# Attention over all keys: the next pair's scores ahead of the weighing in PE's order of odd items

## The diff under test

In the loop of PE the call of `score` goes from behind `weigh` to ahead of it. Both happen in the same turn only in odd turns; a turn without `score` is as it was.

```diff
             for i in range(items + LAG + 4):
                 if 0 <= i - LAG < items:
                     turn(i - LAG)
+                if i % 2 and i + 1 < items:
+                    score((i + 1) // 2)
                 if i >= LAG + 4:
                     weigh(*divmod(i - LAG - 4, 4))
-                if i % 2 and i + 1 < items:
-                    score((i + 1) // 2)
```

## The program it belongs to

```python
def _L1_attn_ref(x, w_qkv, b_qkv, w_out, b_out, w1_rpe, b1_rpe, w2_rpe, b2_rpe):
    ...
    q, k, v = (heads(q), heads(k), heads(v))              # B, 16, T, 8
    scores = jnp.einsum('bhtd,bhsd->bhts', q, k) / np.sqrt(D_HEAD)
    scores = scores + _rpe_bias(T, w1_rpe, b1_rpe, w2_rpe, b2_rpe)[None]
    attn = jax.nn.softmax(scores, axis=-1)
    out = jnp.einsum('bhts,bhsd->bhtd', attn, v)
    ...
    return out @ w_out + b_out
```

## The kernel as it stood

| | |
|---|---|
| time, median of 3 runs (lowest, highest) | 1361.89 us (1301.56, 1383.99) |
| profiled execution: its time, its span | 1299.6 us, 1297.8 us |
| this attention's items | about 525 to 674 us of the span |
| granted clock of TensorE, 536 to 656 us | 1.00 |
| busy, 596 to 626 us (30 us) | PE 30.00, VectorE 27.77, ScalarE 28.31 us |
| bias and maximum on VectorE, L1696 | 1220 ns, 80 times |
| exponential on ScalarE, L1670 | 1153 ns, 80 times |

### Its profile

How to read it: one execution, slowest core, us unless ns; L and a number is a source line. 1 busy time by engine, 2 the same in 40 slices (tenths; PEclk the granted TensorE clock), 3 DMA queues, 4 the chain that set the end, 5 groups by cost and what they waited for, 6 DMA issues and landing times. The chain is left out here.

```text
span 1297.8 us, 43214 instructions; the slowest of 8 cores (1290.5 to 1297.8 us)
## 1 busy us (share of the span) xinstructions
PE 1084.7 (84%) x16917; PEld 772.4 (60%) x16917; DVE 954.3 (74%) x2480; ACT 768.1 (59%) x1833; POOL 549.1 (42%) x907
## 2 busy tenths in 40 slices
PE   2837767789997823799995899999999999999985
PEld 1625656456655611466662567777777777777764
DVE  5169988767760485799973888888888988888851
ACT  1122422366664102699981687887888877887862
POOL 2123441011111011000002887887878878887840
PEclk9878869689987666799996999999999999999995
DMA  8355000000000003624303112122122122111100
GB/s 237 64 82 81 2 1 4 22 4 4 5 4 2 1 0 100 177 85 137 106 2 124 38 32 84 32 64 86 31 66 84 35 63 84 51 51 30 32 23 11
DMA packets 51398, 69.54 MB, mean 54 GB/s; under 512 B 12848, under 2 KB 43066, under 8 KB 50252
## 3 DMA queue, kind: packets, MB, share of 16 engines
q1 hardware_dynamic: 50884, 66.55, 18.8%
q10 hardware_dynamic: 312, 0.22, 0.1%
HBM read 46.58 MB, written 4.13 MB: 39 GB/s over the span
## 5 line engine op out<-in xcount | busy, mean ns | idle before, releaser
L894 POOL TENSOR_TENSOR w_turned<-w_tc,w_tsn 128x512 f32<-128x512 f32 x120 | 152.7, 1273 | 8.4 <-DVE w_tsn L769 8.2
L1407 ACT ACTIVATE a_prT<-a_psE 128x512 f32<-128x512 f32 (+1 forms) x192 | 100.9, 579 | 67.8 <-PE a_psE L1250 63.5
L518 PE MATMUL w_psQK<-w_wqkv,w_xsT 128*128 128x512 f32 x240 | 128.7, 619 | 10.0 <-DVE w_tsn L769 9.3
L691 ACT ACTIVATE w_pr<-w_psS,w_nmax 128x64 f32<-128x64 f32 x480 | 111.3, 315 | 42.2 <-DVE w_nmax L784 41.6
L922 POOL TENSOR_TENSOR w_qk<-w_turned,w_rn 128x512 f32<-128x512 f32 x120 | 128.0, 1066 | 8.0
L1696 DVE CUSTOM_DVE_ANT_0 c_z<-c_ps,c_bt 128x1024 f32<-128x1024 f32 x80 | 97.5, 1220 | 17.7 <-PE c_ps L1598 14.6
L1670 ACT ACTIVATE c_pr<-c_z,c_nmax 128x1024 f32<-128x1024 f32 x80 | 92.2, 1153 | 21.9 <-DVE c_nmax L1696 16.5
L766 DVE TENSOR_TENSOR w_tc<-w_psQK,w_rot 128x512 f32<-128x512 f32 x120 | 81.7, 681 | 15.2 <-ACT w_sq L659 14.7
L659 ACT ACTIVATE w_sq<-w_psQK 128x512 f32<-128x512 f32 x120 | 72.1, 601 | 35.0 <-PE w_psQK L518 33.5
L1610 PE MATMUL c_ps<-ident,c_pr 128*128 128x128 f32 x640 | 89.1, 283 | 0.3 <-ACT c_prT L1662 0.3
L769 DVE TENSOR_TENSOR w_tsn<-w_psQK,w_rot 128x256 f32<-128x256 f32 x240 | 89.2, 413 | 0.0
(11 more groups left out here) (349 smaller groups left out, 2878.6 us busy)
## 6 DMA issues: line engine op xcount, KB each, us to landing
c_bt<-bias SPq DMA_DIRECT2D x16, 768.0 KB, 6.5
w_vs<-w_v SPq DMA_DIRECT2D x120, 96.0 KB, 2.1
w_wqkv<-Wqkv_dram SPq DMA_DIRECT2D x5, 1536.0 KB, 7.0
w_wo<-Wo_dram SPq DMA_DIRECT2D x6, 512.0 KB, 3.9
w_vs<-w_v SPq DMA_DIRECT2D x96, 32.0 KB, 1.9
V<-x_dram SPq DMA_DIRECT2D x4, 512.0 KB, 6.1
ln_w1T<-e_w1T_dram SPq DMA_DIRECT2D x1, 2048.0 KB
ln_w<-e_w_dram SPq DMA_DIRECT2D x1, 2048.0 KB
```

The costliest lines, as they stand in the source:

```text
L518: pe.matmul(psQK[:], xsT[:, WIN + t * P:WIN + (t + 1) * P], wqkv[:, b, u, 0:2 * GW], start=True, stop=True)\
L691: e = act.activation(pr[:, n % PR, c, keys], psS[:, c, keys], ACT.Exp, bias=nmax[:, n % 2, c, f:f + 1])
L894: pool.tensor_tensor(turned[:, n % 3], tc[:, n % 2].rearrange(flat), tsn[:, n % 2].rearrange(flat), ALU.add)\
L1407: act.activation(prT[:, j % 2, u, 0:width], psE[n % BANKS][:, 0:width], ACT.Exp).then_inc(s["probs"], 1)
```

## Expected

It took a ring of PE and VectorE to bound the attention over all keys, 4.11 against 3.70 us: 36 x 0.41 = 15, about 16 with releases, on 1301.56 gives 1317; predicted 1318 us, range 1308 to 1385.

## On the chip

Slower: a run takes 1.2% more time than it did.

The changed kernel is slower by 1.2%: the ratio of its time to the kernel before is 1.0121, with a 95% interval of 1.0070 to 1.0171. In times: 1334.59 us, median of 4 launches (1313.92 to 1385.86), beside 1331.72 us, median of 4 (1299.25 to 1383.99). Both medians hold launches in which some cores had a lower granted clock on average; the ratio is formed without those, from times like 1299.25 and 1301.56 us before and 1313.92 and 1318.81 us after. So the cost is about 16 us.

What follows compares the result with a forecast made beforehand.

Steps and rivals of the forecast that it cites:

- the prediction's ring: Attention over all keys: scores, weighing, turning, copy, odd item's maximum, its reading, next scores; 4.11 us per two items against 3.70.
- the maximum releases them and not their place in the order: Scores began 0.10 us after the odd item's maximum was read, so moving them ahead on PE makes them no earlier.
- The prediction's 0.46 us: On PE, how long the moved scores still wait for the odd item's maximum, with the 0.56 us weighing waiting behind.
- 36 pairs: Items weighed in odd turns of the attention over all keys; 36 x 0.41 = 15 us added.
- small releases: A few tens of ns for each release not in the rows, making the added 15 us about 16.
- the ring without the weighing: The same ring over PE and VectorE before the change: 3.55 us, below PE's own work, so it did not bind.
- the clock as the way to a larger loss: Granted clock at 1.2 GHz level in a third of pairs: 26 us more, 1343 us; slower over 2%, chance 0.15.

## Afterwards

### Why the prediction's ring held and its absolute time was on the wrong level

- **The main cause.** In the changed kernel one weighing (0.56 us) lies between the scores of a pair and the turning of the next even item. VectorE copies that item before it makes the odd item's maximum, and the next scores wait for this maximum. Start to start this ring is 0.53 + 0.56 + 1.13 + 0.60 + 1.14 + 0.14 = 4.10 us, and the scores come 4.10 us apart on average in place of 3.70, 1.2% of the launch. It is shown from two sides. With VectorE's copy of even items shortened by 0.46 us and PE's order left as changed, the time was that of the kernel before (ratio 0.9998, 0.9984 to 1.0011). With the copies of the odd items shortened by as many columns (30 copies on VectorE, against 40 of even items) it stayed at 1.0117 (1.0099 to 1.0135).
- **The prediction said that the scores do not come earlier, because the maximum releases them and not their place in the order.** The first half came true, the reason holds only by a narrow margin. Before, the scores started 0.56 us behind the start of the weighing ahead of them, as everything does behind a weighing, and mostly 0.16 to 0.19 us behind the start of the maximum's reading; scores that wait for it start 0.14 us behind. So before, PE's full queue released them and the maximum had been there for 0.02 to 0.05 us. Coming earlier in the queue could have gained them no more than that. PE now reaches them early, and in most pairs the profile shows it idle for 0.35 us ahead of them. From start to start the operation ahead of them takes 1.44 us in place of 1.02, so the wait is 0.42 us. The prediction's 0.46 us was read at the old period.
- **It said that the ring becomes 4.11 us and costs 0.41 us in each of 36 pairs, 16 us with small releases.** Measured: 4.10 us on average, 4.20 at most, the stage longer by about 14 us, the launch by 1.21% (interval 0.70% to 1.71%), 16 us of 1300. Small releases were no extra term: the sum from start to start has them in it. That they make the difference from 15 to 16 us is not shown.
- **It said that the ring without the weighing is below PE's work, so that it did not bind before.** With the odd weighing moved behind the even turning, so that the scores were still ahead of it, the ratio was 0.9995 (0.9985 to 1.0005) and the scores came 3.67 us apart. With both weighings in the ring it was 4.55 us and 1.0245 (1.0229 to 1.0262), so the cost goes by what is put in. What it did not see is a second ring that has neither turning nor weighing in it: from the scores through VectorE's even maximum, one copy and the odd maximum to the next scores, 3.66 us before. It changed nothing in the forecast, but it is the floor that was left at 3.67 us when PE's own work had fallen to about 3.56.
- **It named the clock as the way to a larger loss.** It did not come: the granted clock stayed at 1.00, the 2.4 GHz level, in every window of 30 us from 536 to 656 us, with PE busy for 26.89 to 27.57 us of each.
- **The step that failed is the level of the absolute time.** The prediction added 16 us to 1301.56 us, "the lowest of the times before", and gave 1318 us. The time to be forecast was a median, of launches that reach from 1299.25 to 1383.99 us with nothing changed; it came out at 1334.59 us, beside 1331.72 us for the kernel before. So 1318 us is the time of one of the short launches (1313.92 and 1318.81 us were measured), and set beside the medians of before, 1361.89 or 1331.72 us, it is a gain of 3.2% or 1.0% where the text argues a loss of 1.2%. The size of the change should have been put on the median, as a ratio of 1.012: on the 1361.89 us then known that is 1378 us. That too would have been 43 us off, because the median of before itself fell by 30 us from three launches to four; only the ratio could be forecast well.

The Trainium skill, "TensorE: Matmul & The Clock Gate", section "Step-by-step: what each phase is for", says that PE may pull a weight load ahead but that the "MATMULs themselves stay in program order". The traces agree: the weighings that the change puts behind the scores wait for nothing of their own, and from 536 to 656 us none of the 28 starts ahead of the waiting scores; each starts 0.53 to 0.54 us behind them.

### What to carry to other kernels

An operation that waits for another engine's result isn't made earlier by moving it ahead in its queue; what it overtakes is made later. Before moving anything, write down every ring that closes over the engines, from start to start in the timeline, and compare it with the work of the fullest engine: here 3.55 against 3.69 us left 0.14 us of room, and 0.56 us were put in. Another ring, at 3.66 us, left almost none. In a cycle of two items the place of an operation is its neighbours in the cycle and not its place in the source of one item: two different edits gave the same cycle and the same usual period, twice (4.11 us with one weighing behind the scores, 3.67 us with both behind the even turning). And where the times of one kernel lie 6% apart, a change of 1% is forecast as a ratio and put on the same kind of time as it will be compared with.

### What the runs showed of the hardware that was not expected

Two weighings in a row (32 matmuls) took PE 0.99 us from start to start, two single ones 2 x 0.56 = 1.12: set side by side they save 0.13 us. With both weighings behind the even turning this brought PE's own work from 3.69 to about 3.56 us a pair, but the period only from 3.70 to 3.67, because VectorE's ring of 3.67 us was then the longest. That is too little to show in the time (ratios 0.9995 and 1.0002 of the two kernels with this order).

Two turnings in a row into the same PSUM left PE idle for 0.34 us while ScalarE copied the first one out; with a single weighing of 0.56 us between them, as in the kernel before, no such wait is listed beyond one of 0.3 us in 120 us.

VectorE's copy from PSUM took 0.60 us from start to start with 512 columns and 0.14 us with 64, about 1.0 ns a column and an estimated 0.07 us besides, from these two distances. Its recorded length is longer, 0.69 and 0.22 us: the next operation starts before the recorded end.
